# Graph attention on one core: the weight tile formed by one VectorE instruction, without ScalarE's product tile

## The chip, the cores and the metric

The kernel runs on one core of a Trainium2 chip. The metric is the device time of one execution in microseconds (us); the kernel before took 670.35 us as the median of three runs (668.34 to 670.48). A core has TensorE (PE, matrix products into PSUM), VectorE (DVE), ScalarE (ACT), GpSimd (POOL) and SyncE (SP, which here only issues transfers). Each engine has its own instruction stream with a sequencer; streams meet through semaphores.

## The reference

For each of 16 batches, x is 512 x 128 and adj is a 512 x 512 matrix of zeros and ones. There are 8 heads.

```
feat = (x @ fc_w + fc_b) split into 8 heads of 128
q = feat @ q_w + q_b ;  k = feat @ k_w + k_b
masked = leaky_relu(q_i + k_j + (1 - adj_ij) * -1e9, slope 0.01)
attn = softmax(masked over j)
out = sigmoid(concat(attn @ feat) @ fp_w + fp_b + x)
result = layernorm(x + out)
```

For a neighbour the weight is the exponential of the larger of q_i + k_j and 0.01 (q_i + k_j), which is the larger of two products, each of a factor that depends on i and one that depends on j. Common factors of a column j can be moved into the features that the weight is multiplied with, and common factors of a row i cancel in the softmax. So a weight tile costs one product, one maximum and one product with adj, and no exponential for each pair.

## The kernel before, in words

The 512 rows are four chunks of 128 (NC = 4). fc_w and fp_w are folded into one 128 x 128 matrix per head at the start (V), so that a head's projected features are one matrix product of x. All is in float32 but adj, which is bfloat16.

For a batch and a head h there are four weight tiles W[h % 4][:, jc, :] (128 j by 512 i), one for each chunk jc of j. TensorE multiplies each with the features G of that head (128 wide, and a column for the row sum) and adds the four up in PSUM: 16 matmuls a head (`head`, line 629). VectorE then takes the row sums, their reciprocal, and adds the normalised head to acc with four scalar-tensor-tensor instructions (`add_head`, line 804). After eight heads come tanh on ScalarE, statistics on VectorE, a power on GpSimd and the normalisation on ScalarE, all while the next batch runs.

Rows that depend on i (R) and columns that depend on j (BS) come from one small matmul, a maximum over the row, and one exponential on ScalarE (`rows_exp`). VectorE limits R (`clamp`), SyncE writes it to DRAM and reads it back broadcast to all partitions as R_bc (`store_R`, `spread_R`: heads 0 and 1 in part 0, the others in part 1). TensorE transposes the exponentials, and VectorE copies them to BS and into G's last column (`bs_copy`). SyncE then issues four transposing transfers that make adjT from adj_in (`transpose_adj`).

A weight tile is made in two steps. ScalarE forms RS = R_bc times the per-partition scalar BS[:, jc, H + h] (`rs_tiles`, line 443) in one of two buffers (NT = 2). VectorE forms W = max(RS, FLOOR) * adjT (`weights`, line 793), with FLOOR an immediate. Each tile of VectorE waits for the count of s_rs, each of ScalarE for the count of s_w of two heads before.

The order of work on each engine is written out. A batch has eight slots, one for each head h. In slot h VectorE makes the four weight tiles of the head three further on (AHEAD = 3; from slot 5 on they are those of the next batch), then adds head h; slot 0 adds the bias of the next batch's rows, slot 2 `clamp` and `bs_copy`, slots 3 and 4 the statistics of the batch before, slot 6 the mean term. TensorE has head h in slot h and two projections of the next batch in each of slots 2 to 5. The first weight tile of the next batch (slot 5) waits for adjT of that batch. Batches are run by `batches` (line 246): batch 0, then a hardware loop of seven passes with two batches each (`Fori`, line 249), then batch 15. In the loop the count that an instruction waits for is formed by register operations of the engine's sequencer (`wait`, line 240).

Of the kernel before, what the change touches and what calls it, by code (L numbers as in the profile page):

```python
# [34 lines left out]
def graph_attention_resnorm(nc, x, adj, fc_w, fc_b, q_w, q_b, k_w, k_b, fp_w, fp_b, out):  # L35
# [8 lines left out]
    P = 128  # L44
# [4 lines left out]
    EPS = 1e-5  # L49
    FLOOR = 2.0 ** -60  # L50
    LOG_FLOOR = -60 * math.log(2.0)
    S_MAX = 1e38
    TINY = 1e-30
    ROWS = 48
    K0 = 32
    COLS = D + 1
    NT = 2
    NP = 4
# [6 lines left out]
    with ctx:  # L65
# [66 lines left out]
        row_inv = sb("row_inv", [P, NC])  # L132
        RS = sb("RS", [P, NT, NC, N])

# [55 lines left out]

        s_rs = sem("rs_tiles_ready")
        s_w = sem("weight_tiles_ready")
# [64 lines left out]
        def _(sp):  # L257
# [30 lines left out]
            def spread_R(b, part):  # L288
                q = b[0]
                if part == 0:  # L290
                    wait(sp, s_rst, b, 16, 16)
                    wait(sp, s_rs, b, H * NC, -H * NC)
                heads = slice(0, FIRST) if part == 0 else slice(FIRST, H)
                src = R_dram[q:q + 1, heads, :].rearrange("a h n -> a (h n)")
                sp.dma_start(R_bc[q][:, heads, :].rearrange("p h n -> p (h n)"),  # L295
                             src.broadcast_to([P, (heads.stop - heads.start) * N])).then_inc(s_rbc[q][part], 16)
# [104 lines left out]
        def _(act):  # L401
# [40 lines left out]

            def rs_tiles(b, h):
                q = b[0]
                if h in (0, FIRST):
                    act.wait_ge(s_rbc[q][h // FIRST], b[1] * 16 + 16)
                if h == 0:
                    wait(act, s_bs, b, 1, 1)
                for jc in range(NC):
                    wait(act, s_w, b, H * NC, (h - NT) * NC + jc + 1)  # L450
                    act.activation(RS[:, h % NT, jc, :], R_bc[q][:, h, :], ACT.Copy,  # L451
                                   scale=BS[q][:, jc, H + h:H + h + 1]).then_inc(s_rs, 1)

            def x_half_of(b):
# [36 lines left out]
            def body(b):  # L491
                final = is_batch(b, BATCHES - 1)
                for h in range(H):
                    ahead = (b, h + AHEAD) if h + AHEAD < H else (after(b), h + AHEAD - H)
                    if h == 0 and not final:
                        xt_copy(after(b))
                    if h == 0 and is_batch(b, 0):
                        rs_tiles(b, AHEAD - 1)
                    if h + AHEAD < H or not final:
                        rs_tiles(*ahead)  # L500
                    if not is_batch(b, 0):
                        if h == 0:
                            tanh(after(b, -1))
                        if h == 6:
                            normalize(after(b, -1))
                    if not final:
                        prepare(after(b), h)
# [9 lines left out]
            mean_copy((0, 0))  # L517
            rs_tiles((0, 0), 0)
            proj_copy((0, 0), 6)
            for h in range(1, AHEAD - 1):  # L520
                rs_tiles((0, 0), h)
            batches(act, body)
# [161 lines left out]
        def _(dve):  # L684
# [13 lines left out]
            step(dve.memset(row_scale[0:H, :], SLOPE - 1.0))  # L698
            step(dve.memset(row_scale[K0:K0 + 2 * H, :], SLOPE - 1.0))
            step(dve.memset(row_scale[K0:K0 + H, :], 1.0))  # L700
            step(dve.tensor_scalar(row_negscale[:], row_scale[:], -1.0, None, ALU.mult))
            step(dve.memset(row_shift[K0:K0 + 2 * H, :], LOG_FLOOR))
            step(dve.memset(row_shift[K0:K0 + H, :], -LOG_FLOOR))

# [18 lines left out]
            for n, vec in enumerate((q_bc, k_bc)):  # L723
# [5 lines left out]
            step(dve.tensor_scalar(row_const[:, 4:5], row_const[:, 3:4], row_const[:, 2:3], SLOPE - 1.0,  # L729
                                   ALU.add, ALU.mult))  # L730

            def v_copy():
# [46 lines left out]
            def clamp(b):  # L779
                wait(dve, s_exp, b, 1, 1)  # L780
                wait(dve, s_rst, b, 16, 0)
                dve.tensor_scalar(R_rows[:], row_exp[0:H, :], 1.0, None, ALU.min).then_inc(s_clamp, 1)

            def bs_copy(b):
                q = b[0]
                wait(dve, s_bs_ps, b, 1, 1)
                wait(dve, s_rs, b, H * NC, -H * NC)
                wait(dve, s_head, b, H, -H)
                v = ps_misc[:].rearrange("p (c r) -> p c r", r=P)
                dve.tensor_copy(G[q][:, :, :, D], v[:, :, K0:K0 + H])  # L790
                dve.tensor_scalar(BS[q][:], v[:, :, K0:K0 + 2 * H], S_MAX, None, ALU.min).then_inc(s_bs, 1)  # L791

            def weights(b, h):
                q = b[0]
                wait(dve, s_head, b, H, h - NP + 1)
                for jc in range(NC):
                    if h == 0 and jc == 0:
                        dve.wait_ge(s_adjt[q], b[1] * (16 * NC) + 16 * NC)
                    wait(dve, s_rs, b, H * NC, h * NC + jc + 1)
                    dve.scalar_tensor_tensor(out=W[h % NP][:, jc, :], in0=RS[:, h % NT, jc, :],  # L800
                                             scalar=FLOOR, in1=adjT[q][:, jc, :],
                                             op0=ALU.max, op1=ALU.mult).then_inc(s_w, 1)
# [194 lines left out]
```

## Time and profile before

| what | value |
|---|---|
| runs | 668.34, 670.35, 670.48 us |
| profiled execution: own time, span | 668.34 us, 668.3 us |
| TensorE busy | 624.4 us, 93% |
| VectorE busy | 602.1 us, 90% |
| ScalarE busy | 513.5 us, 77% |
| GpSimd busy | 53.3 us, 8% |
| granted TensorE clock, mean | 0.990 |
| DMA | 60.66 MB, mean 91 GB/s |

The span is from the first to the last instruction of the profiled execution. The busy time of an engine is the union of its instructions' durations; instructions of the sequencers (register operations, branches, waits) aren't in it. TensorE's ends are modelled, so its share is not the share of its peak. In the timeline, "[2.13 <-ACT RS L451]" means that the engine sat idle for 2.13 us before the row, and that the profile takes ScalarE's instruction of line 451 for what ended it; this is inferred from the semaphores that the instruction waits for.

### The profile page before, as it was taken

How to read it: one execution, taken by the hardware profiler on the slowest of the kernel's cores; microseconds unless marked ns; L12 is line 12 of the kernel's file. 1: busy time of each engine (PE TensorE's matmuls, PEld its weight loads, DVE VectorE, ACT ScalarE, POOL GpSimd, SP SyncE). 2: the span in 40 equal slices, each digit the busy share in tenths (PEclk: the TensorE clock that was granted, in tenths of full speed). 3: DMA queues.
4: the chain of work that ended last, by engine and by line, in shares of the span. 5: the costliest groups of instructions: out<-in, count | busy, mean ns of one | idle time of the engine just before them, and what ended most of it. 6: DMA issues, size and time to landing. Idle time of an engine off the chain costs nothing.

```text
span 668.3 us, 15224 instructions
## 1 busy us (share of the span) xinstructions
PE 624.4 (93%) x4587; PEld 537.4 (80%) x4587; DVE 602.1 (90%) x1729; ACT 513.5 (77%) x1172; POOL 53.3 (8%) x57
## 2 busy tenths in 40 slices
PE   5799999998999989999899989999899998999994
PEld 3378988887888878888788878888788887888894
DVE  4688998988999988998989989999899998999997
ACT  2668697777978867888678878778797786879852
POOL 1200001010100201001010200102001020100101
PEclk9989999999999999999999999999999999999998
DMA  5726044180533507253170533607163260625001
GB/s 135 186 51 175 1 147 77 39 168 18 158 63 115 106 2 174 46 158 64 41 165 15 158 64 127 94 9 181 33 158 63 87 134 1 164 42 153 23 1 32
DMA packets 66756, 60.66 MB, mean 91 GB/s; under 512 B 36361, under 2 KB 62226, under 8 KB 64658
## 3 DMA queue, kind: packets, MB, share of 16 engines
q1 hardware_dynamic: 58258, 51.79, 29.0%
q0 software_dynamic: 8448, 8.39, 8.7%
q14 instruction: 41, 0.34, 0.2%
q8 instruction: 9, 0.15, 0.1%
HBM read 55.71 MB, written 4.46 MB: 90 GB/s over the span
## 4 chain that ended last, share of the span: by engine, by line
DVE 43%; ACT 18%; issue 16%; DMA 8%; SPq 7%; PE 6%; DVEq 1%; ACTq 1%; POOL 0%; POOLq 0%
DVE W L800 24%; ACT RS L451 12%; DVE acc L827 9%; SPq L281 6%; DMA adjT<-adj_in 5%; ACT G L434 5%; PE ps_head L642 2%; DVE acc L836 2%; DVE row_inv L816 2%; DMA R_dram<-R_rows 2%; PE ps_proj L604 2%; DVE k_max L769 2%; DVEq L244 1%; DVE row_sum L814 1%; SPq L295 1%
## 5 line engine op out<-in xcount | busy, mean ns | idle before, releaser
L642 PEld LDWEIGHTS ps_head<-G,W 128*128 128x128 f32 x4096 | 471.4, 192 | 54.3 <-issue 42.6
L642 PE MATMUL ps_head<-G,W 128*128 128x129 f32 x4096 | 481.9, 276 | 16.0 <-DVE acc L827 11.1
L800 DVE SCALAR_TENSOR_TENSOR W<-RS,adjT 128x512 f32<-128x512 f32 x512 | 335.1, 716 | 30.1 <-ACT RS L451 16.1
L451 ACT ACTIVATE RS<-R_bc,BS 128x512 f32<-128x512 f32 x512 | 330.6, 763 | 1.8 <-DVE W L800 1.8
L434 ACT ACTIVATE G<-ps_proj,BS 128x128 f32<-128x128 f32 x496 | 136.9, 421 | 31.0 <-DVE BS L791 24.6
L827 DVE SCALAR_TENSOR_TENSOR acc<-ps_head,row_inv,acc 128x128 f32<-128x128 f32 x444 | 125.1, 345 | 6.2 <-DVE row_inv L816 2.5
L604 PE MATMUL ps_proj<-V,xT 128*128 128x512 f32 x256 | 120.3, 593 | 0.0
L604 PEld LDWEIGHTS ps_proj<-V,xT 128*128 128x128 f32 x256 | 43.8, 191 | 31.2 <-issue 28.7
L469 ACT ACTIVATE result<-y,mean_rstd,rstd 128x128 f32<-128x128 f32 x60 | 24.7, 483 | 54.7 <-DVE mean_rstd L862 54.7
L363 POOL TENSOR_TENSOR rstd<-var_eps,minus_half 128x4 f32<-128x4 f32 x15 | 15.5, 1033 | 579.3 <-DVE var_eps L858 579.3
L424 ACT ACTIVATE row_exp<-ps_misc,row_bias,row_scale 48x512 f32<-48x512 f32 x16 | 12.4, 775 | 50.3 <-DVE row_bias L776 50.3
L584 PE MATMUL ps_misc<-xT,w_rows 128*48 128x512 f32 x32 | 18.7, 669 | 9.8 <-ACT xT L416 8.9
L816 DVE RECIPROCAL row_inv<-row_sum 128x4 f32<-128x4 f32 x127 | 22.7, 178 | 4.4
L373 POOL TENSOR_TENSOR x_const<-x_in,out_const 128x512 f32<-128x512 f32 x16 | 22.9, 1435 | 0.0
L814 DVE TENSOR_SCALAR row_sum<-ps_head 128x4 f32<-128x4 f32 x127 | 19.5, 154 | 0.5
L827 DVE SCALAR_TENSOR_TENSOR acc<-ps_head,row_inv,x_const 128x128 f32<-128x128 f32 x64 | 18.0, 344 | 1.2
L836 DVE SCALAR_TENSOR_TENSOR acc<-mean_out,empty_row,acc 128x128 f32<-128x128 f32 x64 | 18.2, 348 | 0.5
L356 POOL DMA_DIRECT2D adj_in<-in_adj x16 | 13.0, 812 | 25.6 <-DMA R_bc<-R_dram 18.9
L850 DVE BATCH_NORM_STATS2 bn<-y 128x6 f32<-128x128 f32 x60 | 13.1, 281 | 0.5
L584 PEld LDWEIGHTS ps_misc<-xT,w_rows 128*48 128x48 f32 x32 | 2.8, 128 | 12.7 <-ACT xT L416 11.4
L589 PE MATMUL ps_misc<-ident,row_exp 128*128 128x128 f32 x64 | 10.4, 286 | 2.0 <-ACT row_exp L424 2.0
L612 PEld LDWEIGHTS ps_misc<-v_sum,x_mean_bc 128*128 128x128 f32 x32 | 6.1, 190 | 7.7 <-issue 7.7
(83 smaller groups left out, 174.3 us busy)
## 6 DMA issues: line engine op xcount, KB each, us to landing
R_bc<-R_dram SPq DMA_DIRECT2D x16, 1536.0 KB, 7.7
adj_in<-in_adj POOLq DMA_DIRECT2D x16, 512.0 KB, 5.7
R_bc<-R_dram SPq DMA_DIRECT2D x16, 512.0 KB, 4.3
x_in<-in_x SPq DMA_DIRECT2D x16, 256.0 KB, 2.9
out<-result SPq DMA_DIRECT2D x15, 256.0 KB, 2.3
adjT<-adj_in SPq DMA_TRANSPOSE x64, 6.0
fcw<-in_L_gnn_fc_w SPq DMA_DIRECT2D x2, 256.0 KB, 4.0
fpw<-in_L_gnn_fp_w SPq DMA_DIRECT2D x1, 512.0 KB, 5.8
```

What stands on the lines that cost most here:

```text
L281: sp.dma_start_transpose(adjT[q][:, :, ic * P:(ic + 1) * P], adj_in[q][:, ic, :]).then_inc(s_adjt[q], 16)
L373: pool.tensor_tensor(x_const[q][:], x_in[q][:], out_const[:].unsqueeze(1).broadcast_to([P, NC, D]), ALU.add).then_inc(s_xconst, 1)
L434: a = act.activation(G[b[0]][:, jc, h, 0:D], ps_proj[u % 3][:, k * D:(k + 1) * D], ACT.Copy, scale=BS[b[0]][:, jc, h:h + 1])
L451: act.activation(RS[:, h % NT, jc, :], R_bc[q][:, h, :], ACT.Copy, scale=BS[q][:, jc, H + h:H + h + 1]).then_inc(s_rs, 1)
L469: a = act.activation(result[b[0]][:, ic, :], y[:, ic, :], ACT.Identity, bias=mean_rstd[:, ic:ic + 1], scale=rstd[:, ic:ic + 1])
L604: pe.matmul(ps_proj[u % 3][:], xT[b[0]][:, jc * P:(jc + 1) * P], V[:, HALF * half:HALF * (half + 1), :], start=True, stop=True).then_inc(s ...
L642: m = pe.matmul(ps_head[h % 2][:, ic // 2, o:o + COLS], W[h % NP][:, jc, ic * P:(ic + 1) * P], G[b[0]][:, jc, h, :], start=jc == 0, stop=j ...
L800: dve.scalar_tensor_tensor(out=W[h % NP][:, jc, :], in0=RS[:, h % NT, jc, :], scalar=FLOOR, in1=adjT[q][:, jc, :], op0=ALU.max, op1=ALU.mu ...
L814: dve.tensor_scalar(dst, sums, TINY, None, ALU.max).then_inc(s_sum, 1)
L816: dve.reciprocal(row_inv[:], row_sum[:]).then_inc(s_sum, 1)
L827: n = dve.scalar_tensor_tensor(out=acc[q][:, ic, :], in0=v, scalar=row_inv[:, ic:ic + 1], in1=base[:, ic, :], op0=ALU.mult, op1=ALU.add)
L836: n = dve.scalar_tensor_tensor(out=acc[q][:, ic, :], in0=mean_out[q][:], scalar=empty_row[:, ic:ic + 1], in1=acc[q][:, ic, :], op0=ALU.mul ...
```

## The change

ScalarE's `rs_tiles`, its two buffers and its semaphore are gone. `weights` reads R_bc itself and takes BS[:, jc, H + h], a per-partition scalar in SBUF, in the place of the immediate: W = max(R_bc, BS) * adjT. For this the factors are placed differently: the row R now carries the quotient of the two factors of i, the scalar BS that of the two factors of j, with a common factor of 2^60, and the other column of BS carries the rest. That changes constants of the exponential, the limit of R, and adds one small instruction to the set-up. VectorE now waits for R_bc ahead of heads 0 and 2 and for BS ahead of head 0, as ScalarE did. What waited for the last product tile of an earlier batch waits for its last weight tile.

```diff
-    FLOOR = 2.0 ** -60
-    LOG_FLOOR = -60 * math.log(2.0)
-    S_MAX = 1e38
+    LIFT = 2.0 ** 60
+    LOG_LIFT = 60 * math.log(2.0)
...
-        RS = sb("RS", [P, NT, NC, N])
-        s_rs = sem("rs_tiles_ready")
...
                 if part == 0:
                     wait(sp, s_rst, b, 16, 16)
-                    wait(sp, s_rs, b, H * NC, -H * NC)
+                    wait(sp, s_w, b, H * NC, -H * NC)
...
-            def rs_tiles(b, h):
-                q = b[0]
-                if h in (0, FIRST):
-                    act.wait_ge(s_rbc[q][h // FIRST], b[1] * 16 + 16)
-                if h == 0:
-                    wait(act, s_bs, b, 1, 1)
-                for jc in range(NC):
-                    wait(act, s_w, b, H * NC, (h - NT) * NC + jc + 1)
-                    act.activation(RS[:, h % NT, jc, :], R_bc[q][:, h, :], ACT.Copy,
-                                   scale=BS[q][:, jc, H + h:H + h + 1]).then_inc(s_rs, 1)
...
-            step(dve.memset(row_scale[K0:K0 + 2 * H, :], SLOPE - 1.0))
-            step(dve.memset(row_scale[K0:K0 + H, :], 1.0))
+            step(dve.memset(row_scale[K0:K0 + 2 * H, :], 1.0 - SLOPE))
+            step(dve.memset(row_scale[K0:K0 + H, :], SLOPE))
...
-            step(dve.memset(row_shift[K0:K0 + 2 * H, :], LOG_FLOOR))
-            step(dve.memset(row_shift[K0:K0 + H, :], -LOG_FLOOR))
+            step(dve.memset(row_shift[K0:K0 + 2 * H, :], LOG_LIFT))
+            step(dve.memset(row_shift[K0:K0 + H, :], 0.0))
...
+            step(dve.tensor_scalar(row_const[:, 4:5], row_const[:, 4:5], LOG_LIFT, None, ALU.add))
...
-                dve.tensor_scalar(R_rows[:], row_exp[0:H, :], 1.0, None, ALU.min).then_inc(s_clamp, 1)
+                dve.tensor_scalar(R_rows[:], row_exp[0:H, :], LIFT, None, ALU.min).then_inc(s_clamp, 1)
...
-                wait(dve, s_rs, b, H * NC, -H * NC)
+                wait(dve, s_w, b, H * NC, -H * NC)
...
-                dve.tensor_scalar(BS[q][:], v[:, :, K0:K0 + 2 * H], S_MAX, None, ALU.min).then_inc(s_bs, 1)
+                dve.tensor_copy(BS[q][:], v[:, :, K0:K0 + 2 * H]).then_inc(s_bs, 1)
...
                 for jc in range(NC):
                     if h == 0 and jc == 0:
                         dve.wait_ge(s_adjt[q], b[1] * (16 * NC) + 16 * NC)
-                    wait(dve, s_rs, b, H * NC, h * NC + jc + 1)
-                    dve.scalar_tensor_tensor(out=W[h % NP][:, jc, :], in0=RS[:, h % NT, jc, :],
-                                             scalar=FLOOR, in1=adjT[q][:, jc, :],
+                        wait(dve, s_bs, b, 1, 1)
+                    if h in (0, FIRST) and jc == 0:
+                        dve.wait_ge(s_rbc[q][h // FIRST], b[1] * 16 + 16)
+                    dve.scalar_tensor_tensor(out=W[h % NP][:, jc, :], in0=R_bc[q][:, h, :],
+                                             scalar=BS[q][:, jc, H + h:H + h + 1], in1=adjT[q][:, jc, :],
                                              op0=ALU.max, op1=ALU.mult).then_inc(s_w, 1)
```

The calls of `rs_tiles` in ScalarE's prologue and in its `body` are gone with it.

## Rows read from the trace of the kernel before

**Rows 1.** The page's costliest groups: busy us, mean ns of one | idle before.
```profile
L451 ACT ACTIVATE RS<-R_bc,BS 128x512 f32<-128x512 f32 x512 | 330.6, 763 | 1.8 <-DVE W L800 1.8
```
**Rows 2.** VectorE's waits, 154.6 to 632.4 us: us in total, times, longest.
```profile
DVE W L800 <- ACT RS L451: 14.4, 8, 2.1
DVE W L800 <- DMA adjT<-adj_in: 7.5, 10, 1.5
DVE acc L827 <- DVE row_inv L816: 2.1, 6, 0.4
```
**Rows 3.** One loop pass: us, then busy (instructions) of PE, PEld, DVE, ACT, POOL.
```profile
313.70:393.30 79.60, 76.50 (x569) 66.17 (x568) 73.71 (x209) 64.19 (x149) 6.43 (x6) 1.00 0.39 93
```
**Rows 4.** Timeline of VectorE, 389 to 397 us: start, us, instruction.
```profile
389.31 1.14 DVE L836 SCALAR_TENSOR_TENSOR acc<-mean_out,empty_row,acc 128x128 f32<-128x128 f32 x4
390.37 2.49 DVE L800 SCALAR_TENSOR_TENSOR W<-RS,adjT 128x512 f32<-128x512 f32 x4
...
393.18 1.12 DVE L827 SCALAR_TENSOR_TENSOR acc<-ps_head,row_inv,acc 128x128 f32<-128x128 f32 x4
396.43 0.69 DVE L800 SCALAR_TENSOR_TENSOR W<-RS,adjT 128x512 f32<-128x512 f32 x1 [2.13 <-ACT RS L451]
```
**Rows 5.** Timeline of ScalarE, 387 to 397.3 us.
```profile
392.19 2.58 ACT L451 ACTIVATE RS<-R_bc,BS 128x512 f32<-128x512 f32 x4
```
**Rows 6.** Line 249 (the loop), 387 to 397 us: ns min/median/max, start us.
```profile
L249 ACTq COMPARE_BRANCH  x1: 45/45/45, 387.4 to 387.4; - x1
...
L249 ACTq FUSED_REGOPS  x1: 59/59/59, 387.6 to 387.6; - x1
...
L249 DVEq COMPARE_BRANCH  x1: 63/63/63, 393.3 to 393.3; - x1
L249 DVEq FUSED_REGOPS  x1: 63/63/63, 396.2 to 396.2; - x1
```
**Rows 7.** DMA queues, 394 to 396.5 us: packets, MB, share.
```profile
q14 instruction: 1, 0.01, 0.8%
```
**Rows 8.** VectorE's groups by shape, whole span: busy us, mean ns.
```profile
L836 DVE SCALAR_TENSOR_TENSOR acc<-mean_out,empty_row,acc 128x128 f32<-128x128 f32 x64 | 18.2, 348 | 0.5
...
L772 DVE TENSOR_SCALAR row_bias<-k_max,row_negscale,row_shift 16x1 f32<-16x1 f32 x16 | 4.2, 261 | 0.6
...
L776 DVE TENSOR_SCALAR row_bias<-q_kmax,row_const 8x1 f32<-8x1 f32 x16 | 3.2, 201 | 0.6
...
L709 DVE SCALAR_TENSOR_TENSOR W<-fcw,q_bc 128x128 f32<-128x128 f32 x8 | 2.3, 289 | 4.7 <-DMA k_bc<-in_L_gnn_k_w 4.7
```
**Rows 9.** Line 800 (weight tile), whole span: ns min/median/max.
```profile
L800 DVE SCALAR_TENSOR_TENSOR W<-RS,adjT x512: 668/684/3793, 27.6 to 652.2; 128x512 f32<-128x512 f32 x171
```
**Rows 10.** Timelines of VectorE over the span: idle before in brackets.
```profile
39.63 0.16 DVE L812 TENSOR_SCALAR empty_row<-ps_head 128x4 f32<-128x4 f32 x1 [1.65 <-PE ps_head L642]
...
64.42 2.50 DVE L800 SCALAR_TENSOR_TENSOR W<-RS,adjT 128x512 f32<-128x512 f32 x4 [3.10 <-PE ps_head L642]
...
342.01 3.49 DVE L800 SCALAR_TENSOR_TENSOR W<-RS,adjT 128x512 f32<-128x512 f32 x4 [1.32 <-DMA adjT<-adj_in]
...
380.33 3.58 DVE L800 SCALAR_TENSOR_TENSOR W<-RS,adjT 128x512 f32<-128x512 f32 x4 [0.29 <-DMA adjT<-adj_in]
...
650.35 2.49 DVE L800 SCALAR_TENSOR_TENSOR W<-RS,adjT 128x512 f32<-128x512 f32 x4
```
**Rows 11.** Line 244 (counts of waits) in one pass, 313.7 to 393.4 us.
```profile
L244 DVEq ALU_OP  x124: 40/40/45, 316.7 to 392.0; - x124
...
L244 ACTq ALU_OP  x79: 35/35/35, 314.7 to 390.5; - x79
L244 DVEq EVENT_SEMAPHORE  x39: 21/21/50, 320.0 to 393.0; - x39
```
**Rows 12.** DMA queues in one pass, 313.7 to 393.4 us: packets, MB, share.
```profile
q14 instruction: 5, 0.04, 0.2%
```
**Rows 13.** DMA queues, 390.5 to 391.5 us.
```profile
q14 instruction: 1, 0.01, 3.0%
```

More of the change, by code:

```diff
@@ L56, in graph_attention_resnorm @@
     COLS = D + 1
-    NT = 2
     NP = 4
@@ L493, in body @@
                 for h in range(H):
-                    ahead = (b, h + AHEAD) if h + AHEAD < H else (after(b), h + AHEAD - H)
                     if h == 0 and not final:
                         xt_copy(after(b))
[L497 to L500, printed above, removed]
                     if not is_batch(b, 0):
@@ L517, in _ @@
             mean_copy((0, 0))
-            rs_tiles((0, 0), 0)
             proj_copy((0, 0), 6)
-            for h in range(1, AHEAD - 1):
-                rs_tiles((0, 0), h)
             batches(act, body)
```

## The prediction, as recorded before the result was known

> **What bounds the kernel now.** I read the busy shares first, then what VectorE (DVE) waits for, then the end of one loop pass in the timeline. The shares alone decide nothing: TensorE 93%, VectorE 90%, ScalarE 77% (the table above). The waits do. Over six passes of the loop (two batches each, 154.6 to 632.4 us) VectorE has only three kinds of named wait: on a ScalarE tile 14.4 us in 8, on the transposed adjacency 7.5 us in 10, on its own reciprocal 2.1 us in 6; never on TensorE [rows 2]. So in the loop VectorE sets the pace, with 24.0 us of waits in six passes. A pass is 79.6 us long, with 73.7 us of VectorE busy and 76.5 us of TensorE busy [rows 3]. TensorE is close behind.
>
> The largest of these waits isn't what its label says. In the timeline VectorE ends its head sum at 394.30 (393.18 plus 1.12), and its next weight tile starts at 396.43, "2.13 <-ACT RS" [rows 4]. The four product tiles that it needs were written by ScalarE from 392.19 to 394.77 [rows 5], the first of them (763 ns) by 392.95, so ScalarE was early by over 3 us. What stands there is the loop's turn: VectorE's branch is at 393.3 and its next sequencer instruction at 396.2, 2.9 us later, while ScalarE's turn takes 0.2 us (387.4 to 387.6) [rows 6]. In that hole one packet of instructions is moved and nothing else [rows 7]. The six turns have gaps of 1.95 to 2.13 us, 12.1 us together; the remaining 2.3 us of "ACT RS" waits (two, 1.07 and 1.18 us) stand where the other passes have the adjacency as the releaser (1.3 to 1.5 us). ScalarE's product tiles therefore hold VectorE up nowhere that I can find.
>
> **Part 1, the ScalarE tiles go.** 512 products of 763 ns, 330.6 us of ScalarE's busy time [rows 1], lie beside VectorE and TensorE. Since nobody waits for them, I price their going at 0. If I were wrong, the bound is the whole wait that carries their name, 14.4 us [rows 2]. ScalarE's G copies may come earlier, but TensorE isn't the pace.
>
> **Part 2, the weight tile takes a per-partition scalar.** No 512-wide operation of this kind with such a scalar stands in the trace. Its price is a difference between neighbours. Scalar-tensor-tensor on SBUF, 128 wide: 289 ns with an immediate, 348 ns with a per-partition scalar; on operands of one column a tensor-scalar takes 201 ns with one such scalar and 261 ns with two [rows 8]. So 59 to 60 ns for each. It is not hidden behind the neighbour: four adds with scalar take 1.14 us, (1140-348)/3 = 264 ns from start to start; four tiles with immediate 2.49 us, (2490-684)/3 = 602 ns [rows 4, 8, 9]. Both are 82 to 84 ns less than the duration, so duration differences are pitch differences. The ends: 0 (a long stream hides the fetch) and 65 ns. I take 59 ns, the value of the nearest form: 602 becomes 661 ns, and 512 x 0.059 = 30.2 us.
>
> Of these, some falls into waits. The 12 tiles ahead of batch 0 (0.7 us) go into the 1.65 us wait for the first head [rows 10]. In each batch the adjacency of the next is awaited in slot 5, ahead of its first weight tile; the transfers that make it start at the clamp in slot 2, so the 8 tiles of slots 3 and 4 (0.47 us) lie beside them. Batch 0 has 3.10 us there (the transfer, whatever the label) and absorbs 0.5. Eight of the next fourteen have 1.07 us or more and absorb 0.47 each, 3.8; six have 0.28 to 0.38 (sum 2.0) and lose all of it [rows 10], where one row of each kind stands. The last batch has no such wait and its tile groups start without a gap (650.35) [rows 10], so its 20 tiles count in full. Net: 30.2 - 0.7 - 0.5 - 3.8 - 2.0 = +23.2 us. The 1.1 us by which the tile group beside GpSimd's x_const is longer each batch (3.58 against 2.49) stays [rows 4, 10].
>
> **Part 3, VectorE's instruction stream is shorter.** Each of the 16 weight groups in a pass loses four waits whose count a register operation forms. In one pass VectorE's sequencer runs 124 register operations and 39 semaphore instructions for waits, the engine 208 instructions (209 with an edge) [rows 3, 11]; with 13 smaller ones that makes 384. Off come 64; the new waits (BS once and R_bc twice a batch, each one register operation and at most one semaphore instruction) bring at most 12: about 332. Five packets of instructions of 8 KB each are moved in every pass [rows 12]. ScalarE's pass, 149 engine instructions, 79 register operations and 15 others, 243 in all [rows 3, 11], turns in 0.2 us. So a short enough body turns for free, and 332 lies between 243 (free) and 384 (2 us). Which is it nearer to? The last packet of a pass before the turn is moved between 390.5 and 391.5 [rows 13], under 3 us before the branch at 393.3: at 384 instructions in 79.6 us the body reaches only some 15 instructions into its last block. Without 52 instructions (some 11 us of stream) it doesn't reach that block, and the start of the loop moves by only 5 or 6, since the prologue loses one semaphore instruction in most of its 11 groups and gains a few. I take it that a body with one block less turns as ScalarE's does: -12.1 us, and with it the 0.35 us pause that each pass has once between reciprocal and add (2.1 us less six usual gaps of 0.04): -1.9 us. The ends are 0 and -14.0.
>
> [...]
>
> **Other edits.** BS becomes a copy in place of a minimum, at the same size from the same source: nothing. The added set-up instruction is of one column and once (201 ns at most by rows 8), in a stretch where VectorE waits for TensorE's rows: 0 to 0.2 us. The constants change values only. The waits on the product tiles in SyncE's R_bc load and ahead of BS become waits on weight tiles, done a batch earlier by then. New on VectorE is the wait for R_bc, with the head adds queued behind it; R_bc is issued ahead of the transposes that VectorE awaits anyway, so I put 0.
>
> **Sum.** The profiled run took 668.34 us (span 668.3), the lowest of three; the median is 2.0 above. +23.2 - 14.0 = +9.2: 677.5 for such a run, 679.6 at the median. A pass would be 79.6 + 64 x 0.059 - 0.8 - 2.0 - 0.3 = 80.3 us, still over TensorE's 76.5.
>
> **The rivals.**
> *Turn kept* (0.22). The price of the scalar is there, the fetch at the turn too, since the limit is below 332 instructions. For it: 332 is nearer to 384 than to 243. 670.35 + 23.2 = 693.6.
> *Scalar hidden, turn free* (0.14). A 512-wide stream leaves time to fetch the scalar; then -14.0: 656.4, on the faster side. It decides from about 36 ns downward (14.0 of 23.2, of 59 ns), if the turn is free. Against it: the same 60 ns at 1 and at 128 columns. TensorE's 76.5 us a pass lets it happen (79.6 - 2.3 = 77.3).
> *Scalar hidden, turn kept* (0.06): 670, nothing that VectorE waits for has changed.
> *The product tiles were the wait* (0.04): by the label 14.4 us go and 23.2 come, 679.2, beside my time. It is told from mine by the branch: mine closes the hole only if the packets go.
> *Dearer than forecast* (0.05): a new wait on R_bc or a slower read of it, over 696: the tiles beyond 65 ns.
>
> **Chances.** My forecast has 0.49, own range 674 to 686 (price 54 to 65 ns, absorption 3 us either way, the spread of the runs). The range leaves out the 656 case and what is over 696: 668 to 696. A measurement of this kernel can't tell changes below about 0.3% (2 us). Slower 0.49 + 0.22 + 0.04 + 0.05 = 0.80; within 0.3%: 0.06; faster 0.14.
>
> **What would show it.** Weight tile: 741 to 745 ns median, 0.66 us from start to start; groups of four 2.72 us. Branch to next instruction on VectorE 0.3 us in place of 2.9, and no instruction packets in a pass. Adjacency waits about 0.5 us shorter. VectorE busy up by some 30 us to 95%, ScalarE down to about 27%. The forecast is wrong if tiles stay at 684 ns, if the hole at the turn stays, or if VectorE starts to wait for TensorE or R_bc.

## The result, and the profile after

The changed kernel takes 671.69 us at the median of 12 runs (670.74 to 673.7); the kernel before takes 669.04 us over 12 runs. The ratio is 1.0038, 95% interval [1.0026, 1.005]: slower by 2.6 us, where 9.3 us was forecast. The time lies inside the stated range of 668 to 696 us, but below the 674 to 686 that the forecast gave for its own case; the sign is right and the size is under a third. The profiled execution has a span of 670.7 us and a mean granted clock of 0.993 (0.990 before). In the loop it is 1.00 in both, so TensorE's clock plays no part there.

The page of the changed kernel: busy time of each engine; then the queues that move instructions, packets, MB and share (q8 has 9 packets of 16 KB in every one of the eleven traces, in which TensorE's stream is the same; I take it for TensorE's); then the costliest groups, with busy us, mean ns of one, and the idle time before them.

```profile
PE 633.4 (94%) x4587; PEld 539.8 (80%) x4587; DVE 633.0 (94%) x1730; ACT 207.1 (31%) x660; POOL 57.0 (9%) x57
...
q8 instruction: 9, 0.15, 0.1%
q14 instruction: 9, 0.07, 0.0%
...
L780 DVE SCALAR_TENSOR_TENSOR W<-R_bc,BS,adjT 128x512 f32<-128x512 f32 x512 | 366.5, 777 | 6.4 <-DMA adjT<-adj_in 2.9
```

ScalarE has shed 306 us of busy time, and nothing shows for it in the span. VectorE's went up by 31 us (602.1 before). The packets of q14 fell from 41 in the whole run to 9.

VectorE's waits in the changed kernel, 154.6 to 632.4 us, the stretch of [rows 2]:

```profile
DVE W L780 <- DMA adjT<-adj_in: 2.0, 8, 0.3
DVE W L780 <- PE ps_head L619: 0.2, 1, 0.2
```

2.2 us stand where [rows 2] had 24.0. The weight tile itself in the changed kernel, over the span (ns min/median/max, to set beside [rows 9]):

```profile
L780 DVE SCALAR_TENSOR_TENSOR W<-R_bc,BS,adjT x512: 728/746/3580, 27.1 to 654.6; 128x512 f32<-128x512 f32 x171
```

Its loop's turn and the next batch's adjacency, in the timeline of VectorE (start, us, instruction), which answers to [rows 4] and to the 342.01 line of [rows 10]:

```profile
315.37 1.13 DVE L807 SCALAR_TENSOR_TENSOR acc<-ps_head,row_inv,acc 128x128 f32<-128x128 f32 x4
316.42 2.73 DVE L780 SCALAR_TENSOR_TENSOR W<-R_bc,BS,adjT 128x512 f32<-128x512 f32 x4
...
341.82 3.75 DVE L780 SCALAR_TENSOR_TENSOR W<-R_bc,BS,adjT 128x512 f32<-128x512 f32 x4 [0.30 <-DMA adjT<-adj_in]
```

And its loop line, which answers to [rows 6] (start in us after the three durations):

```profile
L245 DVEq COMPARE_BRANCH  x1: 56/56/56, 315.5 to 315.5; - x1
L245 DVEq FUSED_REGOPS  x1: 63/63/63, 315.8 to 315.8; - x1
```

What the reader is to see: four tiles take 2.73 us, (2730-746)/3 = 661 ns from start to start, as forecast. The hole between branch and next instruction is 0.3 us instead of 2.9, and the tile follows the head sum with no gap. The adjacency wait is 0.30 us where it was 1.32. What remains after it is the longer tile group beside GpSimd's x_const (3.75 against 2.73 us; x_const runs from 342.71 to 344.36), which the forecast left in place.

Lining up VectorE's instructions of the two traces, one by one, and adding up the differences from start to start gives the table below. It sums to +2.3 us, as the spans differ (668.34 to 670.66).

| term | forecast, us | measured, us |
|---|---|---|
| 512 tiles, pitch | +30.2 | +31.2 |
| waits for the adjacency | -6.3 | -10.2 |
| wait ahead of the first head | -0.7 | -1.7 |
| six turns of the loop | -12.1 | -12.6 |
| pause between reciprocal and add | -1.9 | -2.6 |
| starts of other tile groups | 0 | -1.3 |
| start-up, tail, rest | 0 | -0.5 |
| sum | +9.2 | +2.3 |

### The profile page after: what moved, and what is told of

Its sections match the earlier page's. It is cut to its first block, busy times and chain, and to the rows that moved or that the text cites. A ratio compares the mean times of both kernels' runs of the same rounds, so it can differ in the third digit from the quotient of the medians.

```text
span 670.7 us, 13832 instructions
## 1 busy us (share of the span) xinstructions
PE 633.4 (94%) x4587; PEld 539.8 (80%) x4587; DVE 633.0 (94%) x1730; ACT 207.1 (31%) x660; POOL 57.0 (9%) x57
## 4 chain that ended last, share of the span: by engine, by line
DVE 60%; PE 13%; issue 10%; SPq 8%; DMA 7%; DVEq 1%; ACT 0%; POOL 0%; POOLq 0%
DVE W L780 37%; DVE acc L807 12%; PE ps_head L619 7%; SPq L277 7%; DMA adjT<-adj_in 5%; PE ps_proj L581 4%; DVE row_inv L796 2%; DVE acc L816 2%; DMA R_dram<-R_rows 2%; DVE k_max L747 2%; DVE row_sum L794 1%; SPq L291 1%; DVEq L240 1%; DMA k_bc<-in_L_gnn_k_w 1%; DVE R_rows L760 1%
## 5 line engine op out<-in xcount | busy, mean ns | idle before, releaser
L619 PE MATMUL ps_head<-G,W 128*128 128x129 f32 x4096 | 490.9, 277 | 15.6 <-DVE acc L807 13.2
L780 DVE SCALAR_TENSOR_TENSOR W<-R_bc,BS,adjT 128x512 f32<-128x512 f32 x512 | 366.5, 777 | 6.4 <-DMA adjT<-adj_in 2.9
L430 ACT ACTIVATE G<-ps_proj,BS 128x128 f32<-128x128 f32 x496 | 133.2, 397 | 120.1 <-DVE BS L769 103.4
L581 PEld LDWEIGHTS ps_proj<-V,xT 128*128 128x128 f32 x256 | 43.8, 191 | 31.2 <-issue 27.0
L359 POOL TENSOR_TENSOR rstd<-var_eps,minus_half 128x4 f32<-128x4 f32 x15 | 17.1, 1138 | 577.2 <-DVE var_eps L838 577.2
L420 ACT ACTIVATE row_exp<-ps_misc,row_bias,row_scale 48x512 f32<-48x512 f32 x16 | 12.4, 775 | 89.2 <-DVE row_bias L754 89.2
L448 ACT ACTIVATE tanh_z<-acc 128x512 f32<-128x512 f32 x15 | 9.5, 631 | 66.4 <-DVE acc L807 66.4
L369 POOL TENSOR_TENSOR x_const<-x_in,out_const 128x512 f32<-128x512 f32 x16 | 25.1, 1573 | 0.0
L443 ACT ACTIVATE x_half<-x_in 128x512 f32<-128x512 f32 x16 | 10.2, 637 | 25.3 <-DVE y L826 25.3
L412 ACT ACTIVATE xT<-ps_misc 128x512 f32<-128x512 f32 x16 | 9.6, 597 | 11.8 <-PE ps_misc L554 11.8
```

Source lines behind the costliest of these rows:

```text
L369: pool.tensor_tensor(x_const[q][:], x_in[q][:], out_const[:].unsqueeze(1).broadcast_to([P, NC, D]), ALU.add).then_inc(s_xconst, 1)
L430: a = act.activation(G[b[0]][:, jc, h, 0:D], ps_proj[u % 3][:, k * D:(k + 1) * D], ACT.Copy, scale=BS[b[0]][:, jc, h:h + 1])
L581: pe.matmul(ps_proj[u % 3][:], xT[b[0]][:, jc * P:(jc + 1) * P], V[:, HALF * half:HALF * (half + 1), :], start=True, stop=True).then_inc(s ...
L619: m = pe.matmul(ps_head[h % 2][:, ic // 2, o:o + COLS], W[h % NP][:, jc, ic * P:(ic + 1) * P], G[b[0]][:, jc, h, :], start=jc == 0, stop=j ...
L780: dve.scalar_tensor_tensor(out=W[h % NP][:, jc, :], in0=R_bc[q][:, h, :], scalar=BS[q][:, jc, H + h:H + h + 1], in1=adjT[q][:, jc, :], op0 ...
```

## The experiments

The theories. **A**, the forecast's: VectorE sets the pace, the scalar costs its 60 ns a tile in full, and the turn costs 2 us or nothing by how many blocks of instructions, of one 8 KB packet each (0.33 MB in 40 packets on e5's page), the loop's body lies in. **B**: ScalarE's product tiles were real waits, and their going is what pays. **C**: only the length of VectorE's body counts, not where it lies. **D**, formed after e2: something else limits a pass to about 79.4 us. **E**, formed after e5: what made e5 slow is its longer prologue, not a place within a block. Lengths below are the instructions that the traces show from one loop branch to the next: VectorE's body is 384 instructions before and 325 after, and the traces show 206 and 203 ahead of it. ScalarE's body is 243 and 114.

**e1_pad_loop: a longer body by redundant waits.** The changed kernel with, ahead of each tile:

```
+                    if h != 0 or jc != 0:
+                        wait(dve, s_bs, b, 1, 1)
```

> The changed kernel with the former number of waits: ahead of each weight tile VectorE waits once more for BS of the batch, which is there long before. Nothing is computed or awaited in addition; the loop body of VectorE grows from 325 instructions back to about 389. Theory A (the stream's length decides): the 2 us hole at VectorE's turn comes back in all six turns (12.6 us), the pause between reciprocal and add too (2 us), and instruction packets, about 5 in each pass, hold up the adjacency transposes by 0.8 us in every second batch (some 5 us): 686 to 692 us, and some 41 packets on the instruction queue. Theory B (ScalarE's product tiles were what VectorE waited for at the turn, and their going closed the holes): no change, 671 to 673 us, no hole.

Measured: 671.3 us, ratio 1.0044 [1.0027, 1.0061]. The edit missed its purpose. The counts of these waits are shared, so the body grew from 325 to 335 instructions only and not to 389, and the turn stayed free. So it tells nothing between A and C, and since B too expected this time, nothing about B.

**e2_one_wait_a_head: fewer waits on the product tiles.** The kernel before, with ScalarE's tiles kept and one wait for all four of a head:

```
-                    wait(dve, s_rs, b, H * NC, h * NC + jc + 1)
+                    if jc == 0:
+                        wait(dve, s_rs, b, H * NC, h * NC + NC)
```

> The kernel before with one edit: VectorE waits for ScalarE's product tiles once a head (for the last of the four) in place of once a tile. ScalarE still makes all 512 tiles and VectorE's tile keeps its immediate. VectorE's body shrinks from 384 to about 336 instructions. Theory A: the turn becomes free, packets go, the adjacency is no longer held up: 12.6 + 2.2 + about 6.5 us less of VectorE's waits, until TensorE's own 76.5 us a pass binds (79.7 - 3.2 = 76.5): 648 to 654 us. Theory B: the waits on the product tiles are real; waiting for the last of four costs more: 670 us or above.

Measured: 671.41 us, ratio 1.0049 [1.0028, 1.0071], with a body of 336 and the hole at the turn gone. By the time alone this is B's case (670 us or above) and not A's (648 to 654): the gain didn't come, and this is what gave rise to D. VectorE's waits in e2, 154.6 to 632.4 us:

```profile
DVE W L801 <- ACT RS L451: 17.3, 13, 1.3
DVE W L801 <- DMA adjT<-adj_in: 5.1, 12, 0.8
```

One of them in VectorE's timeline of e2:

```profile
351.11 1.14 DVE L837 SCALAR_TENSOR_TENSOR acc<-mean_out,empty_row,acc 128x128 f32<-128x128 f32 x4
353.58 2.50 DVE L801 SCALAR_TENSOR_TENSOR W<-RS,adjT 128x512 f32<-128x512 f32 x4 [1.32 <-ACT RS L451]
```

And ScalarE's timeline of e2 there:

```profile
350.96 2.59 ACT L451 ACTIVATE RS<-R_bc,BS 128x512 f32<-128x512 f32 x4
```

Here the label is true, as it was not in [rows 4]: ScalarE wrote its four tiles from 350.96 to 353.55, and VectorE started at 353.58. The edit made the first tile of a head wait for the fourth product. Once in each batch that is late, by 1.3 us; the whole trace has 18.9 us of it. So e2 removed one wait and built another of about the same sum: lined up with the kernel before, 12.6 us go at the turns and 19.8 us come at this head.

**e4_scalar_load: ScalarE's load put back.** The changed kernel, in which ScalarE still makes all 512 product tiles that nobody reads (it waits for the weight tiles as before, and BS and the R_bc load wait for it again):

```
+                    wait(act, s_rs, b, H * NC, (h - NT) * NC + jc + 1)
+                    act.activation(RS[:, h % NT, jc, :], R_bc[q][:, h, :], ACT.Copy,
+                                   scale=BS[q][:, jc, H + h:H + h + 1]).then_inc(s_rs, 1)
```

> The changed kernel, but ScalarE goes on making the 512 product tiles into two buffers that nobody reads (VectorE waits for them only ahead of BS, a batch later, and R_bc's load does). It tells what ScalarE's relief is worth by itself. Theory A: ScalarE isn't on the path, 0 to 1 us more than the changed kernel, and VectorE's tiles stay at 662 ns from start to start. Theory B: ScalarE's tiles held VectorE and TensorE up (later G copies, later xT), 5 to 15 us more.

Measured: 673.41 us, ratio 1.007 [1.005, 1.009], 1.7 us over the changed kernel, a little over A's 0 to 1 and far from B's 5 to 15. So 308 us of ScalarE's busy time cost at most 1.7, on a body of 307 instructions that now lies badly itself. In the lined-up traces 1.1 us of it is a wait ahead of the first head, outside the loop; what that is comes below. ScalarE's turn in e4:

```profile
L248 ACTq COMPARE_BRANCH  x1: 45/45/45, 311.1 to 311.1; - x1
...
L248 ACTq FUSED_REGOPS  x1: 59/59/59, 314.0 to 314.0; - x1
```

The hole of 2.9 us is there on ScalarE, where nobody waits for it long enough to matter. It isn't a trait of VectorE. B has nothing left here: ScalarE's tiles are worth at most what e4 shows.

**e3_immediate: the scalar taken out.** The changed kernel with the BS factor left out of the weights:

```
-                                             scalar=BS[q][:, jc, H + h:H + h + 1], in1=adjT[q][:, jc, :],
+                                             scalar=1.0, in1=adjT[q][:, jc, :],
```

> The changed kernel with an immediate (1.0) in the place of the per-partition scalar; the factor BS of the weights is left out, everything else stays. It prices the scalar alone, with the turn free and ScalarE relieved. The tile falls from 662 to 602 ns from start to start. Theory A (VectorE paces the changed kernel too): 30.7 us less of VectorE, of which the adjacency takes back some 6 and TensorE's 76.5 us a pass limits the rest: 648 to 656 us. Theory D (a second limit at 79.4 us a pass): 666 to 671 us.

Measured: 646.74 us, ratio 0.9678 [0.9652, 0.9704]. One pass of e3 (columns as in [rows 3]) and its waits over 154.6 to 632.4 us:

```profile
309.00:385.20 76.20, 75.90 (x571) 65.97 (x569) 73.61 (x209) 26.25 (x84) 6.89 (x6) 1.00 0.39 97
```

```profile
DVE W L780 <- DMA adjT<-adj_in: 5.4, 12, 0.8
```

A factor of the weights is left out, so e3 serves for the time alone, which came out just below A's 648 to 656. The scalar alone therefore costs 671.7 - 646.7 = 25.0 us (26.1 between the two spans), where the forecast had 23.2 net. Its pitch is +31.3 in the lined-up traces, and the adjacency waits take back 5.0. The other half of the change is worth -22.0 (668.7, the runs of before beside e3, to 646.7), where the forecast had -14.0. D falls: a pass can take 76.2 us. TensorE is busy for 75.9 of it (its ends are modelled), while VectorE still waits for the adjacency alone, so TensorE is the nearest other limit; no run reached it.

**e5_prologue_pad: the same body, moved.** The changed kernel with 60 one-column memsets in VectorE's prologue, where it waits for parameters:

```
+            for n in range(60):
+                dve.memset(pad[:, n:n + 1], 0.0)
```

> The changed kernel with 60 one-column memsets of a spare buffer ahead of VectorE's wait for the k weights (4.7 us of idle time there). The loop body stays at 325 instructions; it only starts 60 instructions further on in the stream. Theory A in its form by blocks of 8 KB (128 instructions): the body then reaches into a fourth block, so hole, pause and held-up transposes come back: 686 to 692 us. Theory C (only the length of the body counts): turn free, 671 to 674 us.

Measured: 683.99 us, ratio 1.0232 [1.0216, 1.0249]. Not one instruction of the loop differs. VectorE's waits in e5, 154.6 to 632.4 us:

```profile
DVE W L784 <- issue: 11.9, 6, 2.1
DVE W L784 <- DMA adjT<-adj_in: 1.5, 4, 0.8
```

Its loop line:

```profile
L246 DVEq COMPARE_BRANCH  x1: 63/63/63, 319.7 to 319.7; - x1
L246 DVEq FUSED_REGOPS  x1: 63/63/63, 322.7 to 322.7; - x1
```

The hole is back in all six turns, and q14 moves 40 packets. Lined up with the changed kernel, VectorE is 12.1 us later, and the turns have 12.4 us more. C falls. But A had expected 686 to 692, with the pause between reciprocal and add and the held-up transposes back as well. Neither came: the adjacency waits are 1.5 us in 4, and no pause is over 0.2 us. A body that reaches a fourth block brings back the hole at the turn, and not by itself the rest. The label is worth a look too: with no product tile to blame, the same gap is now put down to "issue".

**e6_longer_body: a body of 388.** The changed kernel with a wait per tile in the loop that is met long before:

```
+                    if is_loop(b[1]):
+                        wait(dve, s_w, b, H * NC, h * NC + jc + 1 - 12)
```

> The changed kernel with a wait of its own ahead of each weight tile in the loop (for VectorE's tile of three heads before, done long ago), each with a count of its own, so that none can be shared: VectorE's body grows from 325 to 388 instructions and nothing else is awaited or computed. By blocks of 8 KB, as the shifted start showed: the hole at the turn (2 us, six times) and about 40 packets come back, 683 to 690 us. If waits of the sequencer cost by themselves, more than that.

Measured: 693.67 us, ratio 1.038 [1.0352, 1.0408], 22.0 us over the changed kernel. The waits of e6, 154.6 to 632.4 us:

```profile
DVE W L782 <- issue: 12.2, 6, 2.1
DVE W L782 <- DMA adjT<-adj_in: 4.9, 7, 1.1
DVE acc L809 <- DVE row_inv L798: 2.1, 6, 0.4
```

This is the pattern of [rows 2] with the scalar's price on top: turns, adjacency, pause. Of VectorE's 21.3 us the turns have 12.7, the adjacency 5.3, the pauses 2.2, group starts some 1.3. It came out above the 683 to 690 expected. It shows how much more than the turn a longer stream can cost. The time is that of the forecast's rival with the turn kept (693.6), but e5 is the nearer copy of that case, the changed kernel's own body with the turn not free, and it took 684.0: what lies between the two is where the packets of instructions fall, and the group starts.

**e7_two_waits_a_head: 32 waits fewer in a pass.** The kernel before, with its product tiles and its immediate; tile 0 waits for the second product and tile 2 for the fourth:

```
-                    wait(dve, s_rs, b, H * NC, h * NC + jc + 1)
+                    if jc % 2 == 0:
+                        wait(dve, s_rs, b, H * NC, h * NC + jc + 2)
```

> The kernel before, with VectorE waiting for ScalarE's product tiles twice a head (ahead of tiles 0 and 2) in place of four times: body 352 instructions in place of 384. Theory A (VectorE paces the kernel before and the turn's hole is on its path): turn free, packets gone, no wait of 1.3 us for the last product tile as with one wait a head; VectorE needs 76.3 to 77 us a pass, TensorE 76.5: 652 to 660 us. Theory D (a second limit of about 79.4 us a pass stands behind VectorE, which is why one wait a head gained nothing): 667 to 671 us, with new waits of VectorE for ScalarE or the adjacency in the place of the holes.

Measured: 652.33 us (651.46 to 652.82), ratio 0.9756 [0.974, 0.9771]. It is the kernel before but for these waits, and it beats both: 16 us less than before. Its page and its waits over 154.6 to 632.4 us:

```profile
PE 619.6 (95%) x4587; PEld 534.3 (82%) x4587; DVE 603.5 (93%) x1729; ACT 513.8 (79%) x1172; POOL 53.5 (8%) x57
...
q14 instruction: 10, 0.08, 0.1%
```

```profile
DVE W L801 <- DMA adjT<-adj_in: 5.1, 12, 0.7
```

ScalarE works as much as before (513.8 us), and the 14.4 us that [rows 2] put down to its tiles are gone, so B is refuted in the other direction too. D falls a second time, and e2's missing gain is its own new wait: at the head where e2 lost 19.8 us, e7's wait for the second product still costs 0.19 us a batch, 2.9 us in all.

**e9_pad_128 and e10_two_waits_padded: is it the place within a block?** e9 is e5 with 128 memsets for 60; e10 is e7 with e5's 60 memsets.

> The changed kernel with 128 one-column memsets in VectorE's prologue, where e5 had 60; the loop's body is the same 325 instructions in both. Theory A (what counts is where the body lies in blocks of 128 instructions, the size of one 8 KB packet): 128 shifts it by exactly one block, so it lies in its blocks as in the changed kernel: the turn is free again (branch to next instruction 0.3 us), about 9 packets of instructions in the run, 672 us, up to 3 more if the memsets (some 20 ns each) outlast the wait for the parameters that hides them. Rival E (e5 became slow because the prologue grew or because the loop lies further into the program, not by its place within a block): 128 is more than 60, so the turns cost as in e5 or more: 684 us or over.

> e7 (the kernel before with two waits a head on the product tiles, body 352) with e5's 60 memsets in VectorE's prologue. Theory A: e7's body lies in three blocks because it starts early in one; 60 further on it reaches into a fourth, so the hole at the turn comes back, six times 2 us, and the pause in the pass: 652.3 + 12 to 15 = 664 to 667 us, some 40 packets. Rival (e7 gained by having fewer waits to execute, wherever they lie): 652 to 654 us.

Measured: e9 672.74 us, ratio 1.0049 [1.0032, 1.0066]. More than twice the padding of e5 costs 1 us at most (the interval overlaps that of the changed kernel), and 60 cost 12. The 128 memsets start from 2.4 to 5.9 us, 28 ns from one to the next (some 20 had been expected). The loop line of e9:

```profile
L246 DVEq COMPARE_BRANCH  x1: 56/56/56, 316.8 to 316.8; - x1
L246 DVEq FUSED_REGOPS  x1: 63/63/63, 317.1 to 317.1; - x1
```

E falls, and a shift by 128 puts the body back where it turns free. e10: 668.99 us, ratio 0.9996 [0.9982, 1.001], 16.7 us over e7 and no faster than before, by 60 memsets that never stand in the loop. Its waits over 154.6 to 632.4 us:

```profile
DVE W L805 <- ACT RS L452: 12.5, 6, 2.3
DVE W L805 <- DMA adjT<-adj_in: 6.3, 12, 0.8
DVE acc L832 <- DVE row_inv L821: 2.1, 6, 0.4
```

Turns and pauses are those of [rows 2] again. The adjacency is not: the long waits, up to 1.5 us there, are absent, and the twelve short ones are nearly those of e7. So e7's gain is not that 32 waits fewer are executed; it is that the body, 352 long, ends before it reaches a fourth block. I had expected e10 at 664 to 667. Lined up with e7, the span is 17.8 us longer: the turns have 13.0 of it, the pauses 2.2, the adjacency 2.0.

## Why the forecast was right and wrong

**What bounds the kernel: right.** VectorE paces the loop. Taking 60 ns off its tiles gives 25.0 us (e3), while putting 308 us back on ScalarE costs 1.7 (e4).

**The hole under a false label: right.** The wait "ACT RS" at the turn was not for ScalarE. In all 24 turns of the four traces with the hole (before, e5, e6, e10) a packet of instructions starts in it, 1.0 to 1.3 us after VectorE's branch; in the 42 turns of the other seven traces no hole and no such packet is there. That VectorE waits for the packet is my reading of this. The hole goes with ScalarE's tiles in place (e7) and comes back when the same body is moved (e5, where there are no such tiles, and e10, where there are).

**Part 1, product tiles at 0: right.** e4 bounds them at 1.7 us, its own turn included.

**Part 2, the scalar: right in size.** The pitch went from 602 to 661 ns, the value taken, and the whole of it came to +31.2 against +30.2. What the adjacency waits absorb of it is 5.0 by e3, where 4.3 + 2.0 = 6.3 was forecast. The step as a whole: 25.0 measured, 23.2 forecast.

**Part 3, the shorter stream: the mechanism is right, and this is the step that failed in size.** The -14.0 is where the sum went wrong, and with it "The ends are 0 and -14.0": without the scalar, the rest of the change gives 22 us (e3), outside these ends. The turns (-12.6 for -12.1) and pauses (-2.6 for -1.9) came out near the forecast. What a shorter stream does elsewhere was put at nothing, and a coincidence of the start came on top:

*The adjacency waits: -10.2 in place of -6.3, of which -5.2 came already without the scalar (kernel before to e3).* The forecast took the eight large ones as a fixed chain that can only absorb the scalar. They were long since the transposes themselves were held up. In the records of the kernel before, the four transposes of a batch mostly land 0.4 to 0.5 us apart. In eight of the fifteen batches after the first one gap is 1.3 to 1.9 us, and in exactly those a packet of instructions starts 0.1 to 0.5 us ahead of the landing that the gap follows; but for the 3.10 us of the first such wait, they are also the ones with a wait over 1 us. In the other seven there is neither packet nor gap. In the batch of the 342.01 line of [rows 10] they land at 339.52, 340.00, 341.45 and 341.89 us. Just ahead of the gap the queue view of the kernel before, 339 to 340 us, has one packet:

```profile
q14 instruction: 1, 0.01, 2.7%
```

The packet starts at 339.51. In the changed kernel the same four land at 340.27, 340.76, 341.27 and 341.70, evenly, with no packet. In e6 both are back in every second batch (a packet at 351.39, then 1.3 us between two landings). So a packet of VectorE's stream goes with some 0.8 us in every second batch outside VectorE altogether, on a transfer that it then awaits.

No run moved a packet and nothing else, but the traces of the runs hold a better test than length alone. e5, e10 and e4 (there the packets are those of ScalarE's long body) move as many packets as the kernel before, at other moments. The pages of e6 and e5 have the same line for q14, and those of the kernel before, e10 and e4 have 41 packets each:

```profile
q14 instruction: 40, 0.33, 0.2%
```

In the last twelve batches the kernel before and e6 each have six packets beside transposes and six gaps of 1.3 to 1.5 us, in the same batches. e5, e10 and e4 have no packet there (e10's next ones are at 326.04 and 354.30, the landings from 338.56 to 340.00) and no gap. Ahead of the last twelve batches the packets of q8 play in as well: e4 and e5 have one gap of 2.0 us each after a 16 KB packet of q8 (at 142.13 and 139.20 us), with none on q14. One packet of e1, at 103.97 us between its third and fourth landing, has no gap behind it. So what counts is where a packet falls, not how many there are, and the adjacency waits are 5.1 us of the 9.3 us by which the traces of e5 and e6 differ. The rows for this were at hand: [rows 12] show five packets in a pass, and the forecast accounted only for those about the turn.

*The first head, -1.7 in place of -0.7: a coincidence, and not a gain of the change.* The 1.65 us wait of [rows 10] went entirely, in e3, e7 and e10 too, of which e7 and e10 have neither the scalar nor a free ScalarE; and it is there in e1 (0.98 us) and e4 (1.10 us), which have the scalar. The traces tell what goes with it. One of the twelve tiles ahead of batch 0 runs beside GpSimd's first x_const and takes 3.5 to 3.9 us. In the kernel before, e1, e2 and e4 it is the fourth, the last that TensorE needs for its first head. TensorE then idles over 3 us, and VectorE waits 0.98 to 1.65 us for it later. In the other seven traces it is the fifth or sixth, and there is no such wait. TensorE's timelines of the kernel before and of the changed kernel:

```profile
33.22 2.52 PE L642 MATMUL ps_head<-G,W 128*128 128x129 f32 x10 [3.22 <-DVE W L800]
```

```profile
29.93 2.52 PE L619 MATMUL ps_head<-G,W 128*128 128x129 f32 x10 [0.17 <-DVE W L780]
```

TensorE's granted clock is 0.50 about this place in both, from 30.7 to 37.5 us before and from 29.7 to 33.1 after. So the 1.7 us of the table are luck of the two profiled executions. How often this wait occurs in the other runs isn't known, and with it how much of it is in the 2.6 us between the medians. The forecast had booked the term as absorption of the scalar.

*Starts of tile groups and the ends of the run, -1.8.* With a wait and its register operation fewer ahead of it, the first tile after the batch statistics starts 0.09 us earlier in each batch, 1.3 us in all. It does so in e3 as well, and e6, which puts waits back, gives the 1.3 us back. The forecast had left the sequencer's own work at nothing.

Against these stands 1.0 us more of pitch. Adjacency -3.9, first head -1.0, turns -0.5, pauses -0.7, group starts -1.3, ends -0.5 and pitch +1.0 make -6.9, the whole of what lies between 9.2 and 2.3.

**Why the turn goes free: a guess that came out, and now has a reason.** 332 instructions were forecast, 325 are there: from one branch to the next the register operations fell from 126 to 64, the semaphore instructions rose from 40 to 44, and FUSED_REGOPS fell from 9 to 8. And the choice between "free as 243" and "as 384" rested on the last packet lying some 15 instructions ahead of the body's end. e5, e7, e9 and e10 bear out that way of counting. In blocks of 128 instructions (what shows this size comes below), a body of 325 takes three only if it begins at most 59 instructions into a block, one of 352 at most 32; the body of the kernel before starts 3 instructions later than the changed one's (that of e1 starts 6 later), and its 384 take four unless they begin exactly on a boundary. Any start of 0 to 29 instructions into a block for the changed kernel fits every run; the start itself isn't known. All of the three-block cases (changed, e1, e2, e3, e4, e7, e9) turn in 0.3 us, and all others (before, e5, e6, e10) in 2.8 to 3.1. A body of four blocks with a free turn was not seen.

The size of a block comes from the traces. A packet has 8192 bytes: the kernel before has single ones at 339.51, 365.18 and 390.77 us, 25.6 us apart, in which a body of 384 in 79.6 us runs some 124. Counted in VectorE's stream, in each of five passes, the first and the last of such three packets are 247 instructions apart in the kernel before, 255 to 257 in e6 and 263 in e5, so 124 to 132 to a packet. e9 gives it most closely. With 128 instructions more ahead of the loop its page has one packet more than the 9 of the changed kernel:

```profile
q14 instruction: 10, 0.08, 0.0%
```

The one more starts at 8.14 us, behind the memsets, and each of the nine others stands 128 to 130 instructions further on in the stream than in the changed kernel. 8192 bytes for 128 instructions are 64 bytes for one, an estimate from these counts. The times of e5 and e9 don't decide the size by themselves: a body that may take two blocks, each twice as large, begun in the second half of one, would turn free in the same runs and not in the others.

**The rivals.** Turn kept: not here. Its price of 693.6 us was met by e6 (693.67), with more instructions; the changed kernel's own body with the turn not free took 684.0 (e5), since pauses and held-up transposes, which the rival kept as well, don't follow from the turn. Scalar hidden: refuted by the pitch. Product tiles as the wait: the time it gave (679.2) was beside the forecast's, and e4 and e7 refute the mechanism.

## What to carry to other kernels

When a loop's turn shows a gap of about 2 us on an engine whose branch and next sequencer instruction lie 3 us apart, count the instructions of its body and where it starts: one wait fewer in every second place, or a few instructions more or less ahead of the loop, decided here over 12 to 17 us of 670. Before an operation is moved off an engine that nobody waits for, try what removing its waits alone gives: here that half was worth 16 us with the work left in place (e7), and moving the work cost 25 us on the engine that sets the pace. Compare two versions of a kernel only after the place of their loops is known: an experiment like e10 or e5 shows how a result can turn on it. And look where the packets of instructions fall beside the transfers that the pace-setting engine awaits: their number alone doesn't tell the cost.

## What the runs showed of the hardware

- Sixty instructions, 28 ns from one to the next, in a stretch where VectorE waits anyway, made the kernel 12.3 us slower (e5) or 16.7 us slower (e10); 128 of them cost 1 us at most (e9).
- A loop body that reached into one block of 128 instructions more cost 12.3 us of 672 where its packets of instructions fell clear of the transposed transfers (e5) and, with 63 instructions more, 22.0 us where they fell among them (e6).
- A packet of instructions on its way to VectorE goes with a gap of 1.3 to 1.9 us between landings of transposed transfers that are 0.5 us apart otherwise (8 of 8 batches with a packet, 0 of 7 without). With as many packets at other moments the landings stay even (0 of 12 batches in each of e4, e5 and e10).
- A weight tile that ran beside GpSimd's first x_const took 3.5 to 3.9 us in place of 0.68 to 0.75. Where it was the fourth tile, TensorE idled over 3 us and VectorE waited 0.98 to 1.65 us (4 of 4 traces); where it was the fifth or sixth, VectorE did not wait there (7 of 7).
- A 512-wide scalar-tensor-tensor costs 60 ns more with a per-partition scalar than with an immediate (746 against 686 ns at the median, pitch 661 against 602), the same as at one and at 128 columns [rows 8].
- The same gap at the turn carried the label of a ScalarE tile in kernels that have such tiles (before, e10), and "issue" in those that don't (e5, e6).
